# Graph layers with a third one-hot buffer, an earlier finish of layer 2's rows, and a shorter tile schedule

### What does this kernel compute?

```python
def conv(z, W, b):                       # norm = dis[src] * dis[dst]
    msg = (z @ W)[src] * norm[:, None]
    return segment_sum(msg, dst, num_segments=6250) + b
z = conv(relu(conv(layernorm(x), W1, b1)), W2, b2)
x = x + z / maximum(norm(z, axis=-1), 1e-12)
flat = layernorm(x)                      # 6250 x 256
probs = softmax(flat @ router.T)         # 8 experts, the best two, gates normalised
h = silu(flat @ w1[e].T) * (flat @ w3[e].T)      # hidden 682
x = x + sum_e gate_e * (h @ w2[e].T)
```

### What was edited?

Layer 1: a third pair of one-hot buffers lies where the edge list's source and destination numbers were (they are loaded again in the branch that handles leftover edges, which these inputs do not take). Units 0 to 3 of a block now use buffers 0, 1, 2, 1, and wait for other counts. The order on VectorE changes: both `values` ahead of the next block's first unit, and `window_sum` and `marks` ahead of its second unit. On TensorE the prefix sums of the block after next are done by the fourth batch instead of the fifth, and the product with W2 comes after the third batch instead of the fourth. The norms of the weights are taken at the start instead of after the first product.

Layer 2: VectorE finishes a block's rows (norm, residual, moments, normalised rows) before it takes the next block's sums; TensorE turns and routes them within the next but one block's sums (`d - 2` in place of `d - 3`), and the ranks of a group come one block earlier. The last groups have 6 and 3 blocks in place of 5 and 4.

Between layer 2 and the experts: the schedule's loop of four instructions for each of seven experts becomes five instructions on a 106x7 table, and the SyncE queue reads its first two list positions before it waits for the scattered rows.

```diff
-SIZES = (8, 8, 8, 8, 8, 5, 4)
+SIZES = (8, 8, 8, 8, 8, 6, 3)
-POSTS = {8 * g + 11: g for g in range(5)} | {NB - 2: 5, NB + 1: 6}
+POSTS = {8 * g + 10: g for g in range(5)} | {NB - 2: 5, NB + 1: 6}
...
+        cell_hot.append([cell_pairs(of[:, 0:hot_cols]) for of in (src_t.bitcast(F32), dst_f)])
+        HOT = (0, 1, 2, 1)
+        CELLS_BY = (4 - BATCHES, 2, 8 - BATCHES, 6)
...
@@ cell_hots @@
-                    if not (first and u < 2):
-                        gate(dve, cells_counted, BATCHES * d + (2 * u if u >= 2 else u + 1))
+                    if not (first and u < 3):
+                        gate(dve, cells_counted, BATCHES * d + CELLS_BY[u])
...
-                ins = v.tensor_tensor(cell_hot[u % 2][a][:, 0:cells_of // 2],
+                ins = v.tensor_tensor(cell_hot[HOT[u]][a][:, 0:cells_of // 2],
@@ block_hots @@
                     values(d + 2, 0)
+                    values(d + 2, 1)
                 if not last:
                     cell_hots(d + 1, 1 - dr, 0, 0)
-                if bucket:
-                    values(d + 2, 1)
-                if not last:
                     cell_hots(d + 1, 1 - dr, 0, 1)
...
                     halve(d + 2)
+                    window_sum(d + 2)
+                    marks(d + 3)
                 if not last:
                     cell_hots(d + 1, 1 - dr, 1, 0)
                 if bucket:
-                    window_sum(d + 2)
-                    marks(d + 3)
                     rank(d + 2, window)
                     keep_ranks(d + 2, window)
@@ rounds, TensorE @@
-                    if bucket and q == 3:
-                        prefix(d + 2, 3)
+                    if bucket and q in (2, 3):
+                        prefix(d + 2, 2 * q - 2)
...
-                    if q == 3 and not first:
+                    if q == 2 and not first:
                         agg_times(d - 1, 1 - dr)
-                    if bucket and q < 5:
-                        prefix(d + 2, (0, 1, 2, 4, 5)[q])
+                    if bucket and q < 4:
+                        prefix(d + 2, (0, 1, 3, 5)[q])
@@ layer 2, TensorE @@
-                    if d >= 3 and q == 3:
-                        turn_t(d - 3)
-                    if q == 3 and d - 2 in POSTS:
-                        ranks(POSTS[d - 2])
-                if d >= 3:
-                    route(d - 3)
+                    if d >= 2 and q == 0:
+                        turn_t(d - 2)
+                    if d >= 2 and q == 1:
+                        route(d - 2)
+                    if q == 3 and d - 1 in POSTS:
+                        ranks(POSTS[d - 1])
@@ layer 2, VectorE @@
             for b in range(NB + 2):
-                if b < NB:
-                    take_sums_late(b)
-                turned = std_turned(b - 2) if b >= 2 else None
-                if b < NB:
-                    z_rows(b)
                 if 1 <= b <= NB:
-                    kept = norm_kept(b - 1)
-                if b >= 2:
-                    need(turned)
-                    normal_rows(b - 2)
-                if 1 <= b <= NB:
-                    need(kept)
+                    need(norm_kept(b - 1))
                     need(made(v.reciprocal(column(red, b - 1), column(red, b - 1))))
                     residual(b - 1)
                     moments_of(b - 1)
+                    need(std_turned(b - 1))
+                    normal_rows(b - 1)
                 if b - 1 in POSTS:
                     place(POSTS[b - 1])
                 if b in POSTS:
                     choose(POSTS[b])
+                if b < NB:
+                    take_sums_late(b)
+                    z_rows(b)
@@ the schedule @@
-            for e in range(NE - 1):
-                v.tensor_scalar(flag, tile_no, ends[:, e:e + 1], None, ALU.is_ge)
-                then(v.tensor_scalar(taken, tile_no, ends[:, e:e + 1], tiles[:, e:e + 1], ALU.is_ge, ALU.mult))
-                v.tensor_tensor(expert, expert, flag, ALU.add)
-                then(v.tensor_tensor(rel, rel, taken, ALU.subtract))
+            then(v.tensor_tensor(passed, tile_no.unsqueeze(2).to_broadcast([P, NT, NE - 1]), by_tile(ends), ALU.is_ge))
+            then(v.tensor_reduce(expert, passed, AX, ALU.add))
+            then(v.tensor_tensor(passed, passed, by_tile(tiles), ALU.mult))
+            then(v.tensor_reduce(taken, passed, AX, ALU.add))
+            then(v.tensor_tensor(rel, tile_no, taken, ALU.subtract))
```

More of the change, by code:

```diff
@@ L170, in build, with cell_pairs @@
         rows = shared[:, 0:SLOTS * JT * D].bitcast(F16).rearrange("p (s j d) -> p s j d", s=SLOTS, j=JT)
-        cell_hot = [[shared[:, (2 * r + q) * hot_cols:(2 * r + q + 1) * hot_cols].bitcast(BF16).rearrange("p (g n t) -> p g n t", g=CELLS, t=2)
-                     for q in range(2)] for r in range(2)]
+        def cell_pairs(flat):
+            return flat.bitcast(BF16).rearrange("p (g n t) -> p g n t", g=CELLS, t=2)
+        cell_hot = [[cell_pairs(shared[:, (2 * r + q) * hot_cols:(2 * r + q + 1) * hot_cols]) for q in range(2)] for r in range(2)]
+        cell_hot.append([cell_pairs(of[:, 0:hot_cols]) for of in (src_t.bitcast(F32), dst_f)])
+        HOT = (0, 1, 2, 1)
+        CELLS_BY = (4 - BATCHES, 2, 8 - BATCHES, 6)
         slot_hot = [shared[:, 4 * hot_cols + j * third_cols:4 * hot_cols + (j + 1) * third_cols].bitcast(BF16).rearrange("p (g n t) -> p g n t", g=THIRD // 2, t=2)
@@ L308, in build @@
         h = hid[:, HP:2 * HP]
+        behind_s1 = hid[:, HP:]
         hT = hid[:, 2 * HP:].rearrange("p (c n) -> p c n", c=NHC)
@@ L594, in _ @@
                 sp.dma_start(gr_i[0:GP, :], dst_spans).then_inc(left_moved, 16)
+                sp.wait_ge(left_moved, 16)
+                sp.dma_start(src_t, src).then_inc(left_moved, 16)
+                sp.wait_ge(left_moved, 32)
+                sp.dma_start(dst_f.bitcast(I32), dst).then_inc(left_moved, 16)
                 sp.wait_ge(left_phase, 1)
                 sp.dma_start(bounds_dram.rearrange("(p q) c -> p (q c)", q=GQ), gbo[0:GP, :]).then_inc(left_moved, 16)
-                sp.wait_ge(left_moved, 32)
+                sp.wait_ge(left_moved, 64)
                 sp.dma_start(bounds, bounds_dram.rearrange("(a g) c -> a (g c)", a=1)).then_inc(left_moved, 16)
@@ L611, in _ @@
                 sp.dma_start(rest_dram[0:NB * P, :].rearrange("(b p) d -> p b d", p=P), left_sums[:, 0:NB]).then_inc(left_moved, 16)
-                sp.wait_ge(left_moved, 80)
+                sp.wait_ge(left_moved, 112)
             def fetch_cells(d, q):
@@ L692, in _ @@
             fill(sp, 0)
+            sp.wait_ge(sched_ready, 1)
+            first_rows = [sp.value_load(sched_i[0:1, 1, r:r + 1], min_val=0, max_val=NE * REGION - P) for r in range(2)]
             wait_rows_stored(sp)
@@ L695, in _ @@
                 sp.wait_ge(scattered[g], 32 * size)
-            sp.wait_ge(sched_ready, 1)
             sp.wait_ge(fills_landed, 16 * NE)
-            with sp.Fori(0, NT // 2, 1) as i:
+            for r in range(2):
+                sp.dma_start(xg[:, r], lists[bass.ds(first_rows[r], P), :]).then_inc(tile_loaded[r], 16)
+            with sp.Fori(0, NT // 2 - 1, 1) as k:
                 for r in range(2):
+                    i = k + 1
                     row = sp.value_load(sched_i[0:1, 1, bass.ds(2 * i + r, 1)], min_val=0, max_val=NE * REGION - P)
@@ L765, in _ @@
             act.wait_ge(weights_loaded, 16 * 5)
+            junk = xg.rearrange("p r d -> p (r d)")
+            for n, of in enumerate((gw[:, 0].rearrange("p k n -> p (k n)"), gw[:, 1].rearrange("p k n -> p (k n)"), b1col[:])):
+                nc.scalar.activation(junk[:, 0:of.shape[1]], of, ACT.Square, accum_out=squares_of_w[:, n:n + 1]).then_inc(weights_squared, 1)
+                act.wait_ge(weights_squared, n + 1)
+            act.wait_ge(norms_summed, 1)
+            nc.scalar.activation(norms_of_w[:], psNorms, ACT.Sqrt).then_inc(norms_rooted, 1)
             act.wait_ge(shifts_made, 1)
@@ L792, in _ @@
                 turned(r, r)
[L793 to L796, removed]
             def in_turn(i, last=False):
@@ L894, in block_cells @@
                         cut_agg(d - 1, 1 - dr)
-                    if q == 4 and not first:
-                        keep_product(d - 1, 1 - dr, stores)
                     if q == 3 and slots_of_next:
                         keep_slots(d + 1, 1 - dr, first)
-                    if bucket and q < 5:
-                        for c in ((0,), (1,), (2,), (3, 4), (5,))[q]:
+                    if q == 3 and not first:
+                        keep_product(d - 1, 1 - dr, stores)
+                    if bucket and q < 4:
+                        for c in ((0,), (1,), (2, 3), (4, 5))[q]:
                             keep_prefix(d + 2, c)
@@ L919, in stage_ids @@
                             nc.scalar.copy(idx_ring[:, r, :], src_t[:, bass.ds((k * SLOTS + r) * JT, JT)]).then_inc(idx_staged[r], 1)
+                act.wait_ge(left_moved, 48)
                 stage_ids(0)
@@ L967, in _ @@
```

(61 more changed lines are left out.)

4 lines of the change are left out of this document (removed).

### What did one profiled run look like?

How to read it: one execution, slowest core, us unless ns; L and a number is a source line. 1 busy time by engine, 2 the same in 40 slices (tenths; PEclk the granted TensorE clock), 3 DMA queues, 4 the chain that set the end, 5 groups by cost and what they waited for, 6 DMA issues and landing times.

```text
span 2961.9 us, 68329 instructions
## 1 busy us (share of the span) xinstructions
PE 2681.4 (91%) x21969; PEld 2171.5 (73%) x21970; DVE 1631.9 (55%) x3515; ACT 961.7 (32%) x1869; POOL 262.5 (9%) x210
## 2 busy tenths in 40 slices
PE   3976999999999999999899999994999999999998
PEld 2874777777777777777798898884677777777776
DVE  9987777777777777777223323334233333333333
ACT  1545445455455444544211111111222222222221
POOL 0000000000000000000002012213111111111112
PEclk9996999999999999999999999997999999999999
DMA  3000111111112121111477677665122212211211
GB/s 118 0 0 26 72 73 72 72 71 73 73 70 75 73 74 73 70 73 71 142 207 215 185 233 216 206 198 188 27 32 32 32 32 32 32 31 32 32 31 25
DMA packets 188126, 251.15 MB, mean 85 GB/s; under 512 B 25235, under 2 KB 184194, under 8 KB 187574
## 3 DMA queue, kind: packets, MB, share of 16 engines
q1 hardware_dynamic: 160096, 216.84, 23.1%
q0 software_dynamic: 20352, 26.26, 5.1%
q10 hardware_dynamic: 7596, 6.94, 0.7%
HBM read 131.14 MB, written 119.46 MB: 85 GB/s over the span
## 4 chain that ended last, share of the span: by engine, by line
PE 71%; DVE 13%; issue 9%; DVEq 2%; ACT 2%; DMA 1%; SPq 0%; POOL 0%; POOLq 0%; ACTq 0%
PE ps L1136 27%; PE ps L1322 17%; PE ps L1339 10%; PE ps L1106 3%; PE ps L1118 3%; PE ps L1331 2%; PE ps L1096 2%; DVE late L1583 2%; DVE late L1572 2%; DVE late L1601 2%; PE ps L1090 2%; PE ps L1153 1%; PE ps L1078 1%; ACT tiles L821 1%; DVE w L1483 1%
## 5 line engine op out<-in xcount | busy, mean ns | idle before, releaser
L1136 PE MATMUL ps<-w 128*128 128x256 f16 x4802 | 601.6, 279 | 9.4 <-issue 9.4
L1136 PE MATMUL ps<-acc,w 128*128 128x256 f16 x4802 | 546.9, 275 | 21.3 <-DMA w<-cells 21.3
L1136 PEld LDWEIGHTS ps<-acc,w 128*128 128x128 f16 x4802 | 473.1, 99 | 79.3 <-DMA w<-cells 16.4
L1136 PEld LDWEIGHTS ps<-w 128*128 128x128 f16 x4802 | 464.2, 100 | 74.8 <-issue 16.7
L1322 PE MATMUL ps<-w,tiles 128*128 x1696 | 507.3, 452 | 2.9 <-DVE hid L2025 2.2
L1614 DVE TENSOR_TENSOR late<-late,w 128x1792 bf16<-128x1792 bf16 (+1 forms) x392 | 381.9, 986 | 183.2 <-PE ps L1118 175.8
L1322 PEld LDWEIGHTS ps<-w,tiles 128*128 128x128 f32 x1696 | 321.8, 190 | 155.9 <-issue 5.1
L859 ACT CAST w<-ps 128x896 f16<-128x896 f32 x343 | 309.7, 903 | 127.0 <-PE ps L1118 117.7
L821 ACT ACTIVATE tiles<-ps 128x392 bf16<-128x392 f32 x294 | 185.2, 630 | 328.4 <-PE ps L1096 328.3
L734 POOL DMA_INDIRECT expert_lists<-late,pos_i x98 | 96.9, 989 | 1969.0 <-DVE pos_i L1966 1941.2
L2025 DVE TENSOR_TENSOR hid<-hid,ps 128x684 f32<-128x684 f32 x106 | 91.9, 867 | 311.6 <-PE ps L1331 294.2
(11 more groups left out here) (254 smaller groups left out, 3065.8 us busy)
## 6 DMA issues: line engine op xcount, KB each, us to landing
cells<-w SPq DMA_DIRECT2D x343, 224.0 KB, 1.9
w<-cells SPq DMA_DIRECT2D x343, 224.0 KB, 3.3
tiles<-expert_lists SPq DMA_DIRECT2D x106, 130.0 KB, 2.0
w<-rest_rows SPq DMA_DIRECT2D x49, 128.0 KB, 2.1
acc<-in_x SPq DMA_DIRECT2D x1, 6144.0 KB
late<-in_x SPq DMA_DIRECT2D x48, 128.0 KB, 2.1
out_rows<-late ACTq DMA_DIRECT2D x48, 128.0 KB, 3.1
w<-in_w SPq DMA_DIRECT2D x23, 237.0 KB, 3.1
```

What stands on the lines that cost most here:

```text
L1136: mm = nc.tensor.matmul(psSum[dr], cells[q][:, c], of[:, part, q * CELLS + c], start=q == 0 and c == 0 and part == 0, stop=q == BATCHES - ...
```

### What were the times without the change?

| what | before |
|---|---|
| median of 3 runs | 2969.51 us (2966.12 to 2970.64) |
| the profiled execution's own time | 2964.16 us |
| its span | 2961.9 us |
| mean granted TensorE clock | 0.964 |
| TensorE matmul busy | 2681.4 us (91%) |
| VectorE busy | 1631.9 us (55%) |
| ScalarE busy | 961.7 us (32%) |
| GpSimd busy | 262.5 us (9%) |
| TensorE busy in 700 to 1150 us (layer 1) | 416.00 of 450 us |
| TensorE busy in 1500 to 1650 us (layer 2) | 145.25 of 150 us |
| TensorE busy in 2000 to 2100 us (end of layer 2) | 53.45 of 100 us |
| TensorE busy in 2300 to 2900 us (experts) | 600.00 of 600 us |

### What happened to the run time?

Run time went down by 4.8%.

The changed kernel takes 2825.49 us (median of 4 runs, 2823.38 to 2826.54) against 2967.82 us before on the same chip (2962.52 to 2970.64): a ratio of 0.9522, 95% interval 0.9505 to 0.9538. That is 142 us off, where 72 were predicted. The profiled execution spans 2824.7 us, at a mean granted clock of 0.98; the one before spans 2961.9 us at 0.964.

A forecast was written before the change was run, and what follows sets the result against it. TensorE was taken to set layer 1's pace while stopping for VectorE. Terms 60 + 14 + 3 = 77 us took 2969.5 to about 2893; as ScalarE may keep some, 2897 us was predicted, range 2862 to 2932.

The forecast's parts named there:

- the sums of layer 2: Layer 2's sums on TensorE: claimed to stay as they are, as TensorE is busy there; no gain counted.
- the end of layer 2: Last groups of layer 2 to the experts: group 5 chosen a block earlier, three blocks in the last group; 14 us.
- the start: Start of the kernel, where the weights' norms are now taken: claimed to give about 3 us.
- its own 77 us: Whole kernel: 60 us from layer 1, 14 from the end of layer 2 and 3 from the start.
- two thirds of TensorE's wait for VectorE: Layer 1: of 1.9 us idle a block, 1.25 us expected to go, about 60 us over 48 blocks.
- VectorE's wait of 3.24 us for a free buffer: Layer 1, one block, before the next block's first unit: the third buffer was to take this wait out.
- a ring: Layer 1: VectorE waits for TensorE's buffer reads, TensorE for VectorE; 176.2 us and 89.9 us of waits from 250 to 1400 us.
- the earlier product with W2 gives part of that back: Layer 1: this product and one more prefix sum now lie between first and third slot product; no separate size given.
- begin and end 13 us sooner: End of layer 2, GpSimd's scatters: some 13 us sooner with group 5 chosen a block earlier and three blocks last.
- The part of the schedule that was changed: Between layer 2 and the experts: the schedule's 8 us shrink to about 4, mostly beside the scatters.
- The way to a slower kernel that was named: Layer 1: tighter prefix sums and earlier W2 product make TensorE wait for ScalarE's copies, 2 us a block; 2980 us, slower 0.03.

### Why was the prediction wrong?

The direction was right and the size was half of the measured one: 72 us were predicted, 142 measured. The main cause is layer 1, 95 us of it: with a third one-hot buffer, and prefix sums and product with W2 earlier on TensorE, TensorE waits less for VectorE, and its clock no longer falls behind the waits. The forecast failed in two steps. It priced TensorE's waits in layer 1 without the clock (35 us too little, nearly all of it the clock), and it put the sums of layer 2 at no change (28.6 us too little, without the last block's interval). Against that, the end of layer 2 gave 5.3 us less than forecast and the start 2.2 less, and 4.0 us came in the stretches that it did not name; with its own 77 us that makes the 137.2 us between the two profiled spans.

**Layer 1: the wait was sized rightly, the clock was left out.** The prediction took two thirds of TensorE's wait for VectorE away, 1.25 of 1.9 us a block or 60 us. Over the same 44 blocks (23.92 us each before, not the 24.3 that the prediction read from its window; 21.89 after) TensorE's idle time fell from 79.5 to 23.1 us, 1.28 us a block. But TensorE also did the same 9944 matmuls in 940.2 us in place of 973.2, since the granted clock no longer fell from 1.00 to 0.50 behind some of the waits (mean 0.97 before, 1.00 after): another 0.75 us a block. The step that failed is the sum that counted a wait only at its own length. It was to be seen in the profile before: the granted clock was 0.97 over layer 1 where the experts' 600 us had 1.00, and the busy time held the slow matmuls. Layer 1 gave 95 us in all, two thirds of the measured 142, and is the main cause.

**Layer 1: how the parts work.** The prediction said that the third buffer takes away VectorE's wait of 3.24 us for a free buffer, in a ring in which VectorE and TensorE each waited for the other, and that the earlier product with W2 gives part of that back. That was wrong about the orders: the buffer pays mostly with them. With the third buffer and all orders of before a block took 23.33 us in place of 23.92. VectorE, freed of the buffer, stood 2.3 us a block waiting for ScalarE's copy of that product. With VectorE's new order and the old orders on TensorE and ScalarE nothing was left of the gain (23.90 us; this wait was 91.8 us in a window of 962). With all new orders but two buffers it took 23.91 us. So the earlier prefix sums and product, moved together, are not a cost but the larger part of the gain once the buffer is there. And in the changed kernel VectorE still waits 3.44 us a block for TensorE, now ahead of the values. VectorE's own new order is no part of the gain: with it put back alone the kernel took 2814.9 us, 10 us less, at 21.66 us a block.

**Layer 2: "the sums of layer 2 themselves stay, as TensorE is busy there".** This step failed outright. Layer 2 lost 34.5 us between its first and last sums, 28.6 of them before the last interval. It was read from a stretch in which TensorE was 97% busy, but over the whole of layer 2 it stood idle 30.4 us of 578.7 (0.5 of 544.2 in the changed kernel), and its busy time was 4.5 us longer, at a granted clock of 0.99 in place of 1.00. VectorE stood about 9.7 us in the choice of experts for every group of blocks, not only of the last but one, which the prediction had looked at: 58.0 us in six groups. The cause is the order of ScalarE's program, where the exponentials stood behind logits that TensorE sent a whole block later. In the kernel before, the exponentials moved ahead of those logits, alone, gave 36 us (2965.6 to 2929.7) and took the wait to 9.7 us, and layer 2 to 541.1 us, below the changed kernel's 544.2. So finishing a block's rows ahead of the next sums is not needed for the gain. In the changed kernel the exponentials still stand behind logits, but by its program TensorE delivers these early in the next sums; that this alone would do was not run.

**The end of layer 2: 14 us expected, 8.7 found.** The interval of the last two takes of sums fell from 17.7 to 11.8 us (5.9, part of the 34.5 above), and the way from there to the first tile by 2.8. The prediction let the scatters of the last groups begin and end 13 us sooner. Against the last sums taken they did begin 10.0 us sooner and ended 8.3 us sooner (24.3 us after them in place of 32.6), but from there to the first tile it took 5.4 us more (13.9 in place of 8.5). The term that was left out is the 4.9 MB of weights whose loads begin with the last sums: the scatters and fills, which come sooner behind the last sums, now meet more of them. In the changed kernel without the last 2.8 MB of these the first tile came 7.9 us sooner; what they cost in the kernel before was not run. The Trainium skill, "Trainium Kernel Development and Optimization", Key Constraints, says that transfers issued from SyncE, ScalarE and GpSimd all run on the same 16 DMA engines and interleave; this agrees with the run. The part of the schedule that was changed went from 8.3 to 4.1 us, as expected, and lies beside the scatters and their landing in both kernels.

**The start: 3 us expected, 0.8 found.** VectorE is busy for 43 to 49 of each 50 us in the first 200 us before and after; the norms of the weights had not been what it waited for.

**The way to a slower kernel that was named, ScalarE's copies holding TensorE up,** did not come: TensorE waits 5.3 us in all for ScalarE's copies of prefix sums, against 4.3 before and against the 2 us a block of that forecast.

What stays open: how the gain of TensorE's new order splits between the earlier prefix sums and the earlier product with W2; what that order gives with two buffers and VectorE's old order; and what in VectorE's new order costs the 10 us. None of these was run.

### What carries over to other kernels?

Count TensorE's waits at their own length and at what the clock costs behind them: where the granted clock of a stretch is under 1.00, take the busy time at full clock from another stretch and add the difference to what there is to gain. When a buffer is added to let an engine run ahead, look for the next thing that this engine will wait for, because until that comes earlier too the buffer can be worth little (here 0.59 us a block alone, 2.26 with the product and prefix sums earlier). Each engine here works through its program in order, as the exponentials moved ahead of the logits show (VectorE's wait for them fell from 58.0 to 9.7 us). So a short instruction that another engine waits for belongs ahead of one that waits for late data. Search for it also where the busiest engine seems to have no idle time, over the whole stage and not in one stretch of it.

### What did the runs show of the hardware that was not expected?

- Waits of 0.3 to 0.74 us, three of them in 4 us, came right ahead of a fall of the granted clock to 0.50 in the kernel before (in one block at 707 us, and not in the next, with waits of 0.54, 0.73 and 0.74 us). In the changed kernel, with TensorE idle 23.1 us in 963, the granted clock was 1.00 in every 40 us of layer 1 up to 1340 us; with the third buffer and the old orders, idle 55.9 us in 1027, it was 0.98 and the busy time 30 us longer. How the two kinds of block differ was not settled.
- ScalarE's change between copies or square roots and exponentials showed as one table load of 1.28 us with the exponentials 10 ns behind it (load at 1909.03, exponentials at 1910.32 us) and none of the further 1.38 us of draining that the Trainium skill, "ScalarE: Activation LUTs", section "What ACT_TABLE_LOAD costs", adds to it; here the measurement decides.
